# Layer 1 self-attention: three output products ahead of the transposes, two small results in another bank, another order in the drain

**Profiler page.** How to read it: one execution, slowest core, us unless ns; L and a number is a source line. 1 busy time by engine, 2 the same in 40 slices (tenths; PEclk the granted TensorE clock), 3 DMA queues, 4 the chain that set the end, 5 groups by cost and what they waited for, 6 DMA issues and landing times. The chain is left out here.

```text
span 1527.9 us, 42239 instructions
## 1 busy us (share of the span) xinstructions
PE 1337.1 (88%) x14710; PEld 1024.5 (67%) x14710; DVE 1058.1 (69%) x3440; ACT 810.0 (53%) x2400; POOL 687.7 (45%) x1302
## 2 busy tenths in 40 slices
PE   3888888878899789999999999969999999985980
PEld 2666666655677657777777777747777777764960
DVE  3899999955613268888888888856777777774433
ACT  2555666643233358888888888834444343422640
POOL 1455555531157524444544544432324343445773
PEclk9999999997899979999999999989999999996995
DMA  6655633301011222222222222200000000002425
GB/s 188 192 176 172 224 120 117 120 2 56 15 31 39 83 79 72 80 81 69 79 81 68 82 79 68 75 3 1 1 5 13 12 14 10 14 24 74 114 79 171
DMA packets 78432, 113.92 MB, mean 75 GB/s; under 512 B 12481, under 2 KB 55754, under 8 KB 78161
## 3 DMA queue, kind: packets, MB, share of 16 engines
q1 hardware_dynamic: 70352, 97.93, 19.9%
q0 software_dynamic: 6784, 12.06, 2.5%
q10 hardware_dynamic: 1152, 2.10, 0.4%
HBM read 78.95 MB, written 35.00 MB: 75 GB/s over the span
## 5 line engine op out<-in xcount | busy, mean ns | idle before, releaser
L1823 ACT ACTIVATE c_pr<-c_pS,c_nm 128x257 f32<-128x257 f32 x512 | 235.9, 474 | 76.0 <-DVE c_nm L1953 76.0
L1953 DVE TENSOR_REDUCE c_nm<-c_pS 128x1 f32<-128x257 f32 (+1 forms) x384 | 173.4, 507 | 30.8 <-PE c_pS L1692 30.8
L2283 ACT ACTIVATE s_k<-s_pK 128x512 f32<-128x512 f32 x128 | 76.4, 597 | 178.2 <-PE s_pK L2180 178.2
L2180 PEld LDWEIGHTS s_pK<-s_hT,AH 128*128 128x128 f32 x1024 | 124.1, 195 | 21.4 <-ACT s_k L2283 18.2
L2180 PE MATMUL s_pK<-s_hT,AH 128*128 128x128 f32 x1024 | 137.7, 284 | 0.5 <-ACT s_hT L2278 0.5
L1696 PE MATMUL c_pT<-cst,c_pr 128*128 128x128 f32 x1024 | 133.7, 274 | 0.0
L2201 PE MATMUL s_pM<-BH,s_uT 128*128 128x128 f32 x1024 | 121.7, 278 | 1.5 <-DVE LG L2435 1.5
L2201 PEld LDWEIGHTS s_pM<-BH,s_uT 128*128 128x128 f32 x1024 | 118.7, 195 | 1.9 <-DVE LG L2435 1.9
L1696 PEld LDWEIGHTS c_pT<-cst,c_pr 128*128 128x128 f32 x1024 | 116.9, 142 | 0.4 <-issue 0.4
L1962 DVE COPY c_prT<-c_pT 128x512 f32<-128x512 f32 x128 | 88.5, 691 | 24.0 <-PE c_pT L1696 23.8
L1823 ACT ACTIVATION_READ_ACCUMULATOR c_pr<-c_pS,c_nm 128x1 f32 x512 | 103.8, 203 | 0.0
(11 more groups left out here) (386 smaller groups left out, 3321.9 us busy)
## 6 DMA issues: line engine op xcount, KB each, us to landing
rows_in<-c_blank SPq DMA_DIRECT2D x32, 520.0 KB, 3.3
a_ctxT<-in_ctxT SPq DMA_DIRECT2D x32, 514.0 KB, 3.6
c_ctxT<-in_ctxT SPq DMA_DIRECT2D x128, 128.5 KB, 2.2
a_ctxN<-in_ctxR SPq DMA_DIRECT2D x32, 512.0 KB, 4.3
f_hb<-rows_in SPq DMA_DIRECT2D x39, 130.0 KB, 2.6
f_w<-in_f_w SPq DMA_DIRECT2D x16, 256.0 KB, 3.5
a_ctxL<-in_ctxL SPq DMA_DIRECT2D x128, 16.0 KB, 3.7
f_w<-in_f_w SPq DMA_DIRECT2D x16, 128.0 KB, 3.4
```

Source lines behind the costliest of these rows:

```text
L1823: act.activation(pr[:, b % 2, c, :], pS[:, c, 0:S], ACT.Exp, bias=nm[:, c:c + 1], accum_out=den[:, b % 2, c:c + 1]).then_inc(e_ready.sem, 1)
L1953: dve.tensor_reduce(nm[:, c:end], pS[:, c:end, 0:S], AX.X, ALU.max, negate=True).then_inc(max_ready.sem, 1)
L2180: mm = pe.matmul(pK[:, c % 2, i, :], AH[:, c * HK + i, :], hT[:, p, :], start=True, stop=True)
```

**Starting point.**

| | before |
|---|---|
| median of 3 runs | 1530.01 us (1525.52 to 1532.6) |
| profiled execution | 1529.64 us, span 1527.9 us |
| mean granted TensorE clock over the span | 0.954 |
| TensorE matmul busy | 1337.1 us (88%) |
| VectorE busy | 1058.1 us (69%) |
| ScalarE busy | 810.0 us (53%) |
| GpSimd busy | 687.7 us (45%) |
| 1200 to 1250 us: TensorE, VectorE, ScalarE, GpSimd busy | 48.38, 38.91, 21.11, 21.66 of 50 us, granted clock 1.00 |
| 1350 to 1400 us: the same | 25.67, 27.32, 6.61, 27.14 of 50 us, granted clock 0.73 |

**Computes.**

```python
# self-attention, 16 heads of 64, on xn = rms_norm(layernorm(x))
q, k, v = split(xn @ w_qkv);  sim = (q * scale) @ k.T
x = x + (softmax(sim) @ v) @ w_out
# experts, 8 of them, two for each token
h = layernorm(x)
gates = softmax(h @ gate_W);  tk_g, tk_i = top_k(gates, 2)
tk_g = tk_g / (sum(tk_g) + 1e-8)
y = h
for e in range(8):
    y = y + cw[:, e:e+1] * (relu(h @ W1[e] + b1[e]) @ W2[e] + b2[e])
x = x + y
```

**Patch.** On TensorE, `project` is split: three of its sixteen products (`AHEAD = 3`) open the next slot, ahead of the transposes of the normed rows, and the other thirteen stay where they were. The transposed rows and the logits of the router go to unused parts of a bank of the sums instead of the bank of the output, and the wait for the logits' copy moves from ahead of the output products to ahead of the sums. Behind the loop the last group's output no longer stands behind the logits of the group before. VectorE counts and places batch 6 one slot earlier and counts batch 7 in the last slot. GpSimd's scatters of groups 17 to 25 are issued one or two slots earlier. The product that spreads the expert biases moves from GpSimd, in slot 4, to sixteen copies on ScalarE behind the loop. The loads of the first two row blocks for the experts are issued in this phase, and their buffer and semaphores are allocated before it.

```diff
+AHEAD_ROWS = 2
...
-            sp.wait_ge(scattered, 16 * 2 * G)
-            for i in range(BLOCKS):
+            for i in range(AHEAD_ROWS, BLOCKS):
...
+        pH, pL = pU[:, 1, 0:BG, :].rearrange("p h t -> p (h t)"), pU[:, 1, BG, 0:E]
...
+            sp.wait_ge(table.sem, TABLE)
+            starts = [sp.value_load(row_i[0:1, i:i + 1], min_val=0, max_val=E * TOKENS - BR) for i in range(AHEAD_ROWS)]
+            sp.wait_ge(env["scattered1"], 16 * 2 * G)
+            for i in range(AHEAD_ROWS):
+                sp.dma_start(env["hb"][:, i, :, :], env["rows1_in"][bass.ds(starts[i], BR), :].rearrange("(k p) d -> p k d", p=P)
+                             ).then_inc(env["h_loaded"][i], 16)
...
-            def project(g):
+            def project_first(g):
+                if not early(g, 1):
+                    pe.wait_ge(x_ready.sem, x_ready.at(g - 1))
                 pe.wait_ge(ua_ready.sem, ua_ready.at(g))
                 pe.wait_ge(uv_ready.sem, uv_ready.at(g))
-                for h in range(H):
-                    mm = pe.matmul(pM[:, 0, :], uT[:, h, :, :], BH[:, h, :], start=(h == 0), stop=(h == H - 1))
+                for h in range(AHEAD):
+                    pe.matmul(pM[:, 0, :], uT[:, h, :, :], BH[:, h, :], start=(h == 0), stop=False)
+
+            def project_rest(g):
+                for h in range(AHEAD, H):
+                    mm = pe.matmul(pM[:, 0, :], uT[:, h, :, :], BH[:, h, :], start=False, stop=(h == H - 1))
                 mm.then_inc(y_done.sem, 1)
...
             def slot(g, p, first, last, norm, j, b):
+                if not first:
+                    project_first(g - 1)
                 if not last:
                     norm_T(g + 1, 1 - p)
...
+                if j == "place":
+                    pe.wait_ge(places.sem, places.at(b, 1))
                 scores(g, p)
...
-                if not early(g, 2):
-                    pe.wait_ge(lg_ready.sem, lg_ready.at(g - 2))
                 if not first:
-                    project(g - 1)
+                    project_rest(g - 1)
...
+                if not early(g, 2):
+                    pe.wait_ge(lg_ready.sem, lg_ready.at(g - 2))
                 sums(g, p)
-                if j in (3, "place"):
+                if j in (3, "weigh"):
                     ranks(b)
...
             slots(pe, slot)
+            project_first(G - 1)
+            project_rest(G - 1)
             h5_T(G - 2)
             logits(G - 2)
+            ranks(7)
             pe.wait_ge(lg_ready.sem, lg_ready.at(G - 2))
-            project(G - 1)
-            ranks(7)
             h5_T(G - 1)
...
+            def spread_b2(parts):
+                act.wait_ge(b2_loaded.sem, 16 * HG)
+                act.wait_ge(group_ready.sem, 1)
+                for q in parts:
+                    act.activation(b2_of[:, q, :], b2[:, :], ACT.Copy, scale=group[:, q:q + 1])
...
             slots(act, slot)
+            spread_b2(range(HG))
             gate_exps(7)
...
             for g in range(G):
+                if g == G - 2:
+                    scatter(22)
...
-                if g == 4:
-                    spread_b2()
-                if 10 <= g < G - 2:
+                if 10 <= g < 26:
                     scatter(g - 10)
-                elif g >= G - 2:
-                    scatter(2 * g - 40)
-                    scatter(2 * g - 39)
+                if g == 26:
+                    scatter(16)
+                    scatter(17)
+                if g == 27:
+                    scatter(18)
+                    scatter(19)
+                if g == G - 3:
+                    scatter(20)
+                    scatter(21)
+                if g == G - 2:
+                    scatter(23)
+                    scatter(24)
+            scatter(25)
             copies(G - 2)
-            for g in range(G - 8, G - 6):
-                scatter(g)
+            scatter(26)
             n6.gpsimd(pool, G - 1)
-            for g in range(G - 6, G - 2):
-                scatter(g)
+            scatter(27)
             copies(G - 1)
-            for g in range(G - 2, G):
+            for g in range(28, G):
                 scatter(g)
...
+                if j == "weigh":
+                    count(b)
                 dve.wait_ge(se_ready.sem, se_ready.at(g))
...
-                if j == 3:
+                if j in (3, "weigh"):
                     place_all(b)
-                elif j == "place":
-                    place(b)
...
                 elif j == "weigh":
-                    weigh(b)
+                    place_chosen(b)
+                    weigh_both(b)
                 elif j == "place":
                     choose(b + 1)
+                    count(b + 1)
...
             slots(dve, slot)
-            keep_logits(G - 2)
-            weigh(7)
             add_output(G - 1)
             output_rows(G - 1)
             n6.vector_moments(dve, G - 1)
-            place(7)
+            keep_logits(G - 2)
+            weigh_both(7)
             dve.wait_ge(rows_kept.sem, rows_kept.at(G - 2))
             n6.vector_scale(dve, x_of(G - 1), G - 1)
             add_normed(G - 1)
+            place(7)
             keep_logits(G - 1)
```

More of the change, by code:

```diff
@@ L185, in build_program @@
         env["HH"], env["b2_of"] = sb("HH", [P, G, 2, DQ]), sb("b2_of", [P, G // 2, D])
+        env["hb"] = sb("hb", [P, RB, BR // P, DQ])
+        env["h_loaded"] = [ctx.enter_context(nc.semaphore(f"h_loaded{r}")) for r in range(RB)]
         self_layer1(env)
@@ L1379, in experts_layer1 @@
     nc, io, X, w_loaded = env["nc"], env["io"], env["X"], env["ew_loaded"][1]
-    row_i, expert_i, b1c, scattered = env["row_i"], env["expert_i"], env["b1c"], env["scattered1"]
+    row_i, expert_i, b1c = env["row_i"], env["expert_i"], env["b1c"]
     rows_in, rows_out, (w1, w2) = env["rows1_in"], env["rows1_out"], env["ew"][1]
@@ L1395, in experts_layer1 @@
         N = TG * P
-        hb, token_of, yb = sb("hb", [P, RB, KB, DQ]), sb("token_of", [P, BLOCKS, KB], U32), sb("yb", [P, RB, KB, D])
+        hb, token_of, yb = env["hb"], sb("token_of", [P, BLOCKS, KB], U32), sb("yb", [P, RB, KB, D])
         hT, w1b, hid = sb("hT", [P, 2, BR]), sb("w1b", [P, 2, NF * P]), sb("hid", [P, 2, NF, BR])
@@ L1400, in experts_layer1 @@
         pT, pH, pY, pB = ps("pT", [P, 2, 512]), ps("pH", [P, 2, 512]), ps("pY", [P, 2, 512]), ps("pB", [P, 2, 512])
-        h_loaded = [semaphore(f"h_loaded{r}") for r in range(RB)]
+        h_loaded = env["h_loaded"]
         y_scattered = [semaphore(f"y_scattered{r}") for r in range(RB)]
@@ L2061, in sig @@
             return Signal(ctx, nc, "s_" + name, per, credit)
-        NK = 4
+        NK, AHEAD = 4, 3
         HK = H // NK
@@ L2104, in self_layer1 @@
         h5T_done, h5T_ready = sig("h5T_done"), sig("h5T_ready")
-        TOPS, PROBS, SLOTS1 = 10, 5, 3
+        TOPS, PROBS, SLOTS1, TABLE = 10, 5, 3, 11
         tops, gap_ready, gex_ready, probs, gates_ready = sig("tops", TOPS), sig("gap_ready", 2), sig("gex_ready"), sig("probs", PROBS), sig("gates_ready")
         pair_ready = sig("pair_ready")
-        b2_loaded, group_ready, b2_spread = sig("b2_loaded", 16 * HG), sig("group_ready"), sig("b2_spread")
+        b2_loaded, group_ready = sig("b2_loaded", 16 * HG), sig("group_ready")
         b1T_done, b1T_ready, b1c_done, mine_ready = sig("b1T_done"), sig("b1T_ready"), sig("b1c_done"), sig("mine_ready")
@@ L2205, in h5_T @@
                 pe.wait_ge(n6.h_ready.sem, n6.h_ready.at(g))
-                pe.transpose(pM[:, 1, :], n6.h[:, :], k("ident")).then_inc(h5T_done.sem, 1)
+                pe.transpose(pH, n6.h[:, :], k("ident")).then_inc(h5T_done.sem, 1)
             def logits(g):
                 pe.wait_ge(h5T_ready.sem, h5T_ready.at(g))
-                pe.matmul(pM[:, 2, 0:E], h5T[:, :], gate[:, :], start=True, stop=True).then_inc(lg_done.sem, 1)
+                pe.matmul(pL, h5T[:, :], gate[:, :], start=True, stop=True).then_inc(lg_done.sem, 1)
             def ranks(b):
@@ L2295, in h5_T @@
                 act.wait_ge(h5T_done.sem, h5T_done.at(g))
-                act.activation(h5T[:, :], pM[:, 1, :], ACT.Copy).then_inc(h5T_ready.sem, 1)
+                act.activation(h5T[:, :], pH, ACT.Copy).then_inc(h5T_ready.sem, 1)
+            def spread_b2(parts):
[3 more added lines that the diff above has]
+                    act.activation(b2_of[:, q, :], b2[:, :], ACT.Copy, scale=group[:, q:q + 1])
             def gate_exps(b):
@@ L2336, in _ @@
             pool.tensor_copy(HH[:, :, :, D], token[:, :, :].rearrange("p c g -> p g c")).then_inc(tokens_kept.sem, 1)
[L2338 to L2342, removed]
             def root_of(g):
@@ L2434, in keep_logits @@
                 dve.wait_ge(lg_done.sem, lg_done.at(g))
-                dve.tensor_copy(LG[:, bass.ds(g, 1), :].rearrange("p g e -> p (g e)"), pM[:, 2, 0:E]).then_inc(lg_ready.sem, 1)
+                dve.tensor_copy(LG[:, bass.ds(g, 1), :].rearrange("p g e -> p (g e)"), pL).then_inc(lg_ready.sem, 1)
             def choose(b):
```

**Forecast.** The prediction took TensorE to bound the attention loop and GpSimd's scatters to set the drain's end. It summed 6 + 8.4 + 0.5, about 15 us of 1530.0, to 1515 us, 8 in 10 between 1507 and 1524.

**Effect.** The kernel now needs 1.5% less time.

| | before | after |
|---|---|---|
| median | 1528.22 us (1525.52 to 1532.6, 4 runs) | 1505.33 us (1503.75 to 1506.75, 4 runs) |
| ratio | | 0.9845, 95% interval 0.9823 to 0.9867 |
| profiled execution, span | 1527.9 us | 1502.0 us |
| first to last start of the scores (loop) | 332.68 us | 319.89 us |
| last scores to last scatter (drain) | 35.59 us | 26.47 us |

The five stretches are worked out from starts in the timelines. The three stretches that the change touches gave 12.8 + 9.1 + 0.7 = 22.6 us. The other two hold unchanged code. In the profiles of the other variants the first scores start at 1018.4 to 1024.8 us and the last stretch takes 129.0 to 131.5 us, so their 3.3 us are scatter between executions, not the change.

What follows compares the result with a forecast made beforehand.

Steps and rivals of the forecast that it cites:

- the two mechanisms that it named: Attention loop: three output products run in TensorE's idle gap; drain: eight scatter issues move to earlier groups.
- the loop's term: Attention loop: 0.2 us for each of 29 groups from filling TensorE's idle time, 6 us.
- Products ahead: Ahead of scores and first transpose: three of sixteen output products, 0.70 us, fill 0.30 us idle a group.
- The wait that it makes: Ahead of the weighted sums: taking 0.70 us from the stretch before them makes a new wait of about 0.06 us.
- The step to 0.2 us a group: Attention loop: from 0.30 us idle and a 0.06 us wait, 0.2 us was counted for each of 29 groups.
- The expert biases: Drain: the b2 copies move to ScalarE, said to be idle there for over 3 us; no gain was counted.
- The drain: 8.4 us forecast: Behind the loop: GpSimd's scatters set the end; 14 remain, some 20 us instead of 28, saving about 8.4 us.
- Its count of 22 scatters: Drain before the change: 22 GpSimd issues between 1364.28 and 1392.33 us, 1.27 us apart.
- the forecast's condition: Drain: last slots come in time, as routing of the last two groups ends some 6 us earlier.
- the full clock for the last output: Drain: the last projection, 5.68 us before, starts some 4 us earlier at the full clock.
- The first loads: End of the attention phase: loading two row blocks before it ends may give 0.5 us.
- The way to be slower: Softmax wait costs 0.5 us net a group, held-back routing leaves the drain 5 us gain: 1540 us; slower 0.05.

**Why the prediction was right in direction and too small.**

The kernel took 1505.33 us where 1515 us (1507 to 1524) had been forecast. The direction held, and so did the two mechanisms that it named: work moved into idle time of TensorE, and fewer scatters behind the loop. The main cause of the gain is the three output products ahead of the transposes: with none of them ahead and all else as changed, the loop took 11.05 us more. The drain, with six scatters less behind the loop and an earlier last output, gave 9.1 us, the bias product that left GpSimd 2.35 us, the earlier loads 0.7 us. What failed in the prediction is the loop's term: it was mis-sized, and one cost that the change removes was not in the sum.

**The loop: 6 us forecast, 12.8 us measured.** This is the main miss.

- *Products ahead, 0.2 us a group forecast, 0.36 us measured.* With none of the products ahead, plain slots take 10.58 instead of 10.22 us. The forecast took the gap from the idle column, 0.30 us a group. That column starts where the recorded end of the last matmul lies. The starts show more. In a plain slot before the change, sixteen matmuls for the keys, the two transposes and the scores follow each other in TensorE's timeline:

```profile
1181.19 2.05 PE L2180 MATMUL s_pK<-s_hT,AH 128*128 128x128 f32 x16
1183.44 0.32 PE L2169 MATMUL s_pU<-cst,s_xn 128*128 128x128 f32 x1 [0.20 <-DVE s_xn L2413]
1183.60 0.27 PE L2206 MATMUL s_pM<-cst,s_n_h 128*128 128x128 f32 x1
1183.93 1.07 PE L2186 MATMUL s_pS<-s_k,s_hT 128*32 128x512 f32 x8
```

  After the change the six recorded matmuls of the three products stand in between:

```profile
1171.85 2.05 PE L2189 MATMUL s_pK<-s_hT,AH 128*128 128x128 f32 x16
1173.73 0.83 PE L2212 MATMUL s_pM<-BH,s_uT 128*128 128x128 f32 x6
1174.40 0.27 PE L2178 MATMUL s_pU<-cst,s_xn 128*128 128x128 f32 x1
1174.51 0.27 PE L2221 MATMUL s_pU<-cst,s_n_h 128*128 128x128 f32 x1
1174.71 1.07 PE L2195 MATMUL s_pS<-s_k,s_hT 128*32 128x512 f32 x8
```

  From the first key matmul to the scores it is 2.74 us before and 2.86 us after. The six matmuls take 0.67 us from start to start (1173.73 to 1174.40), 0.11 us each, so without them the stretch is 2.19 us: 0.55 us of idle time was filled. Ahead of the sums 0.18 us came back: from the last eight key matmuls to the sums it is 0.99 us before (1179.13 to 1180.12) and 1.17 us after (1169.61 to 1170.78). That leaves 0.37 us, near the 0.36 us measured. The Trainium skill says the same of matmuls in a stream (TensorE: Matmul & The Clock Gate, section Step-by-step: what each phase is for): the drain of one overlaps the fill of the next, so they follow more closely than one alone takes. The trace agrees, 0.11 us apart at 0.27 us each.
- *The wait that it makes, 0.06 us forecast, 0.18 us measured from start to start.* The mechanism, TensorE reaching the sums before VectorE's softmax, was right. With five products ahead the idle time ahead of the sums is 11.9 us between 1100 and 1330 us, and the loop loses all it had won (332.61 us). Work ahead pays only until ScalarE's copy of the last keys is ready, which the scores need: they start 0.05 us behind that copy with none and with two products ahead, 0.18 us with three and 0.63 us with five. Two were enough, with slots of 10.14 us.
- *The step to 0.2 us a group.* A gap of 0.30 us less a wait of 0.06 us is 0.24 us; the step down to 0.2 us had no row behind it and cost another 1 us.
- *The expert biases, 0 us forecast, 2.35 us measured.* The forecast looked at where this work goes, ScalarE in the drain, and not at where it comes from. One GpSimd instruction of 3.61 us stood in the chain that makes the normed rows of a later group and made one slot 12.82 us long. With that part alone changed, the slot was 10.58 us. "GpSimd is busy 45%" says nothing on an instruction that stands ahead of a norm.
- 11.05 + 2.35 = 13.4 us, 0.6 us more than the 12.8 us seen; with none of the products ahead, seven slots at the start of the loop were 0.08 us slower than in the kernel before. Why is open.

**The drain: 8.4 us forecast, 9.1 us measured.** The forecast let GpSimd need some 20 us for 14 scatters where it had needed 28 us, and this held: 28.05 us from the first scatter to the end of the last became 19.56 us. Its count of 22 scatters before was wrong, but did not enter the sum. There are 20 in this stretch, so the change takes six out of it, 7.6 us at 1.27 us each; 0.8 us is a shorter wait of GpSimd for the last group's norm, 0.43 instead of 1.27 us. The other 0.6 us of the drain is a first scatter that follows the last scores sooner. With the old order of the scatters alone put back the drain is 7.3 us longer.

The scatters alone didn't set the end, as the forecast had it: the last output did, too. In the kernel before with the biases moved, it ran 0.97 us longer (6.65 us) and the drain 1.0 us. In the changed kernel with the last output put behind the logits again (and ScalarE's copies behind that), the drain is 6.0 us longer, 3.6 us of it by the later start and 2.4 us by a lower clock. So the forecast's condition, that the last slots come in time, was a full half of it. The two costs don't add; each alone would set the end, and in the changed kernel they end together: with two products ahead, discarded products in TensorE's last idle stretches to hold its clock, and three of the scatters issued still earlier, GpSimd waited 0.79 us for the last slots and the drain stayed 26.49 us. What VectorE's earlier counting is worth within the 9.1 us was not tested alone.

The forecast counted on the full clock for the last output. In the profile it had it (26 matmuls in 3.07 us), but in five other kernels, with the output in the same place, it took longer and the drain was up to 2.9 us longer. So 9.1 us is the good case, and luck of this execution; 7.2 us is the other, with three products ahead.

**The first loads, issued ahead of the experts' phase: 0.5 us forecast, 0.7 us in the rows.** Too small to see in the time: with these loads back in the experts' phase the kernel took 1505.41 us.

**The way to be slower** was a net 0.5 us more for each group, by the wait for the softmax, and a last routing held back by VectorE's counting and ScalarE's copies. The softmax did become a wait, but of 0.18 us, and each group gained 0.36 us net. The sixteen copies on ScalarE ran 4.77 us and the drain did not show them: where the last output ran at the lower clock for 5.4 us, the drain was 28.44 us with the copies on ScalarE and 28.44 us with the product back on GpSimd.

Summed, the terms should have been 12.8 + 9.1 + 0.7 = 22.6 us: 1505.6 us from the median of 1528.22 us. With the drain at the lower clock it would be 20.7 us and 1507.5 us; the four times (1503.75 to 1506.75 us) don't tell which drain each run had.

**What to carry to other kernels.**

Size a gap on TensorE from start to start, and not from the idle column: take where the next matmul could have begun after the start of the last one, by a place in the trace where two follow closely. Move work into it only up to the time at which the next operand is ready, for what goes beyond comes back as a wait behind it: here the third product made a slot 0.08 us longer, and the fourth and fifth together 0.45 us. And when work is moved from one engine to another, price the place that it leaves, by what waits for the instruction behind it, as well as the place that it goes to.

**What was not expected of the hardware.**

The granted clock of TensorE falls in some executions and not in others at the same place of the same code. In seven profiles with the last output in the same place, TensorE sat idle for 0.77 to 1.90 us ahead of the last sums (1.44 us in four of them) and for 1.5 us ahead of the last output. The output then ran at 1.00 (2.4 GHz) in two profiles, both with 1.44 us, and at 0.50 (1.2 GHz) for most or part of it in five, two of them with the same 1.44 us. With ten discarded products in those two gaps it was 1.00 in all four profiles. The same thing happens at the start of the loop: behind 2.92 us of idle time in the first slot the second scores came 9.8 us behind the first in most profiles (10.25 us with five products ahead) and 12.4 to 12.7 us in three. The Trainium skill (TensorE: Matmul & The Clock Gate, section What's actually happening) says that the number of slow matmuls differs from run to run of the same kernel, and these profiles agree. With the bias product back on GpSimd, TensorE idled 2.38 us in one slot, the granted clock fell to 0.50, and the delay cost 4.2 us. In the kernel before, the same instruction left it idle for 2.55 us, the clock stayed at 1.00, and the delay cost 2.24 us.
